# Eight-core macaron block: quantised weight shares tile 0's steps, scratch transfers are merged, value products run in pairs, and unread matmuls fill planned gaps

### What does this kernel compute?

```python
def quant(x, delta):                       # blocks of 32
    amax = max(abs(xb));  scale = exp2(floor(log2(amax)) - 2) * exp2(0.5 * tanh(4 * delta))
    xs = xb / scale;  q = sign(xs) * fp4_round(clip(abs(xs), 0, 6));  return scale * q
def ffn(x):                                # delta_act: one number, delta_w: one per block
    return quant(x, delta_act) @ quant(weight, delta_w).T + bias
def attn(x):                               # 16 heads of 8, causal, 512 tokens
    q, k, v = (split_heads(x @ W.T) for W in (Wq, Wk, Wv))
    return (softmax(mask(q @ k.T / sqrt(8))) @ v) @ Wo.T
x = x + 0.5 * ffn(layernorm(x))
x = x + attn(layernorm(x))
x = x + 0.5 * ffn(layernorm(x))
```

### What was edited?

There are four parts, and the constants of the plan (times, priorities, one look-ahead rule) are other ones too, so the order of the steps differs throughout.

1. The feed-forward weight is loaded into slot 0 of the array whose slot 1 holds tile 0, and the quantising steps of chunk 0 run over both. Thirteen weight steps of VectorE become three. Chunk 0's first feed-forward product uses the unsplit float32 weight, so the split is needed from chunk 1 on.
2. The first stage has four chunks (1, 1, 2 and 4 tiles) in place of five; the split and the saves keep five chunks. The scratch tensor and the stacks are laid out by chunk, so a chunk of two tiles is loaded by four transfers in place of eight. Two loads are issued by ScalarE.
3. Value products of tiles with one group of heads per block run two groups after one wait. Exp slots go from four to five.
4. Where the plan has TensorE idle for over 0.6 us, matmuls of 512 columns that nobody reads are put ahead of the step's own waits.

```diff
-WEIGHT_STEPS = 13
+WEIGHT_STEPS = 3
-TOP_UNITS, EXP_BANKS, SLOTS, OUTPUTS_KEPT = 2, 3, 4, 2
+IDLE_LEAST, IDLE_EACH = 0.6, 0.43
+TOP_UNITS, EXP_BANKS, SLOTS, OUTPUTS_KEPT = 2, 3, 5, 2
-FIRST_CHUNKS = [(0, 1), (1, 1), (2, 2), (4, 2), (6, 2)]
+FIRST_CHUNKS = [(0, 1), (1, 1), (2, 2), (4, 4)]
+SPLIT_CHUNKS = [(0, 1), (1, 1), (2, 2), (4, 2), (6, 2)]
+EITHER_QUEUE = [(0, 2), (0, 3)]
...
     def describe(self):
+            for part in range(1 + PARTS):
+                self.step("load", (c, part), "ACT" if (c, part) in EITHER_QUEUE else "SP", 0.75, [("save", c)])
...
     def ordered(self):
+            near = [node for node in ready if nodes[node]["engine"] == engine and start(node) <= first + PATIENCE]
+            node = max(near, key=lambda node: urge(node) - WAIT_COST * (start(node) - first))
...
+        self.idle, ended = {}, ENGINES_AT["PE"]
+        for node in items:
+            if nodes[node]["engine"] == "PE":
+                gap = self.began[node] - ended
+                early = self.began[node] < self.began["products", self.tops[1]]
+                if gap > IDLE_LEAST and (early or nodes[node]["use"] == TAKE or node[0] == "products"):
+                    self.idle[node] = int((gap - 0.2) / IDLE_EACH)
+                ended = self.ended[node]
...
-        scratch = nc.dram_tensor("qk_scratch", [TILES, 2, PARTS, D, P], bf16, kind="Internal").ap()
+        scratch = [nc.dram_tensor(f"qk_scratch{c}", [2, PARTS, D, n * P], bf16, kind="Internal").ap()
+                   for c, (_, n) in enumerate(SPLIT_CHUNKS)]
...
-                        sp.dma_start(k_stack[part_rows, i].rearrange("r h t -> r (h t)"),
-                                     scratch[i, 1].rearrange("n (d h) t -> d n (h t)", d=DH)).then_inc(k_loaded[i], 16)
+                        sp.dma_start(by_chunk(k_stack, part_rows, c),
+                                     scratch[c][1].rearrange("n (d h) t -> d n (h t)", d=DH)).then_inc(k_loaded[c], 16)
...
             for step, n in plan.steps_of("PE"):
+                for _ in range(plan.idle.get((step, n), 0)):
+                    if early:
+                        spare = TOP[TOP_UNITS - 1][:, 512:1024]
+                    else:
+                        spare = bank if ring is None else TOP[ring % TOP_UNITS][:, 0:512]
+                    mm(spare[:, 0:512].rearrange("p (n t) -> p n t", t=P), ones_bf[:],
+                       ident_bf[:].unsqueeze(1).to_broadcast([P, 4, P]))
...
+                elif step == "a_y" and n == 0:
+                    mm(bank[:, 0:D], ones_bf[:], bias_rhs[:])
+                    mm(bank[:, 0:D], xqT_whole[:], w_whole[:], start=False).then_inc(done(step, n), 1)
...
                 elif step == "pv":
+                    for g in range(each * pair, each * (pair + 1)):
```

More of the change, by code:

```diff
@@ L78 @@
-FIRST_ON_ACT, LAST_ON_ACT = (2, 3, 4), (0, 1, 2)
+FIRST_CHUNKS = [(0, 1), (1, 1), (2, 2), (4, 4)]
+SPLIT_CHUNKS = [(0, 1), (1, 1), (2, 2), (4, 2), (6, 2)]
+EITHER_QUEUE = [(0, 2), (0, 3)]
+FIRST_ON_ACT, LAST_ON_ACT = (2, 3), (0, 1, 2)
 ATTENTION = [0, 1, 2, 3, 5, 6, 7, 4]
 LAST_CHUNKS = [(0, 2), (2, 2), (5, 1), (6, 2), (4, 1)]
[L81 to L94, removed]
@@ L102, in __init__ @@
         self.per_batch, self.first, self.attention, self.last = per_batch, first_chunks, attention, last_chunks
-        self.first_of = {i: c for c, (i0, n) in enumerate(first_chunks) for i in range(i0, i0 + n)}
+        self.split_of = {i: c for c, (i0, n) in enumerate(SPLIT_CHUNKS) for i in range(i0, i0 + n)}
         self.nodes = {}
@@ L149, in normalised, with cold, owner, pv_groups @@
                 if not s.endswith("nmr")]
+    def cold(self, steps, c):
+        return [(s, e, 2.0 * fixed, 2.0 * each, use) if e == "PE" and c < COLD else (s, e, fixed, each, use)
+                for s, e, fixed, each, use in steps]
+    def owner(self, c):
+        return next(k for k, (i0, n) in enumerate(self.first) if i0 <= SPLIT_CHUNKS[c][0] < i0 + n)
+    def pv_groups(self, tile):
+        return max(2, self.block_groups(tile))
     def in_turn(self, steps):
@@ L162, in describe @@
             last = [self.step("act_factor", n, "DVE", 0.17, last, least=TANH_AT)]
[L163 to L166, removed]
+        turned = self.step("weight_T", 0, "PE", 0.45, [("weight", WEIGHT_STEPS - 1)], TAKE)
+        last = [self.step("weight_copy", 0, "ACT", 0.28, [turned], FREE, turned)]
         for n in range(SPLIT_STEPS):
-            last = [self.step("weight_split", n, "DVE", 0.28, last, FREE if n == 1 else None, turned[0] if n == 1 else None)]
+            last = [self.step("weight_split", n, "DVE", 0.2, last)]
         weights = last
-        self.also("weight", 4, ("act_factor", FACTOR_STEPS - 1))
         turned = self.step("wT", 0, "PE", 0.85, [], TAKE, least=WT_AT)
@@ L183, in describe @@
             steps = self.normalised(FIRST, c not in FIRST_ON_ACT)
+            steps = self.cold(steps, c)
+            if not c:
+                at = [s for s, *_ in steps].index("a_scaled")
+                wide = ("a_amax", "a_floor", "a_pow2", "a_inv", "a_scaled", "a_exponent", "a_rounder", "a_sum", "a_rounded")
+                steps = steps[:at] + [INV_FACTOR] + steps[at:]
+                steps = [(s, e, fixed + each * (s in wide), each, use) for s, e, fixed, each, use in steps]
             self.chain(steps, c, n, [], X_AT[c])
@@ L203, in describe @@
             for u in range(self.top_units(i)):
-                ready = [("load", (i, 0))] + [("load", (key, PARTS)) for key in range(i - t, i + 1)]
+                ready = [("load", (self.split_of[i], 0))]
+                ready += [("load", (c, part)) for c in sorted({self.split_of[key] for key in range(i - t, i + 1)})
+                          for part in range(1, 1 + PARTS)]
                 time = BANKS_EACH * (cols + groups * P) * 0.00043
@@ L225, in describe @@
                 self.step("mask", (i, b), "Pool", 0.12 + 0.52 * groups, [exps[-1]])
-                for g in range(groups * b, groups * (b + 1)):
-                    ready = [("mask", (i, b)), ("b_v_copy", self.first_of[i])]
-                    made = self.step("pv", (i, g), "PE", 0.05 + 0.22 * (t + 1), ready, None if g else TAKE, mode="columns")
+                each = self.pv_groups(i)
+                slots.append(("pv", (i, b * groups // each)))
+                if (b + 1) * groups % each == 0:
+                    pair = b * groups // each
+                    ready = [("mask", (i, b)), ("b_v_copy", self.split_of[i])]
+                    made = self.step("pv", (i, pair), "PE", 0.05 + each * 0.22 * (t + 1), ready, None if pair else TAKE, mode="columns")
                     pv_taken = pv_taken or made
-                slots.append(made)
             ready = [slots[-1]]
@@ L249, in describe @@
         for name, *_ in SPLITS:
-            self.in_turn([(name, c) for c in range(len(self.first))])
-        self.in_turn([("load", (i, part)) for i0, n in self.first for i in range(i0, i0 + n) for part in range(1 + PARTS)])
-        self.in_turn([("values_zero", n) for n in range(len(self.first))])
+            self.in_turn([(name, c) for c in range(len(SPLIT_CHUNKS))])
+        for engine in ("SP", "ACT"):
+            self.in_turn([node for c in range(len(SPLIT_CHUNKS)) for part in range(1 + PARTS)
+                          for node in [("load", (c, part))] if self.nodes[node]["engine"] == engine])
+        self.in_turn([("values_zero", n) for n in range(len(SPLIT_CHUNKS))])
         self.in_turn([("products", (i, u)) for i in self.attention for u in range(self.top_units(i))])
@@ L257, in describe @@
         self.in_turn([("mask", (i, b)) for i in self.attention for b in range(self.blocks(i))])
-        self.in_turn([("pv", (i, g)) for i in self.attention for g in range(NG)])
+        self.in_turn([("pv", (i, g)) for i in self.attention for g in range(NG // self.pv_groups(i))])
     def ordered(self):
@@ L301, in start, with urge @@
             return max([begin] + [open_at[bank] for bank in firsts.get(node, ())])
+        def urge(node):
+            return way[node] + nodes[node]["urgent"] + SOONER.get(node[0], 0.0)
         while ready:
@@ L305, in ordered @@
             assert first < math.inf, "no step can begin"
-            node = max((node for node in ready if start(node) == first), key=lambda node: way[node] + nodes[node]["urgent"] + SOONER.get(node[0], 0.0))
+            soonest = min((node for node in ready if start(node) == first), key=lambda node: -urge(node))
+            engine = nodes[soonest]["engine"]
+            near = [node for node in ready if nodes[node]["engine"] == engine and start(node) <= first + PATIENCE]
+            node = max(near, key=lambda node: urge(node) - WAIT_COST * (start(node) - first))
             what = nodes[node]
+            first = start(node)
             items.append(node)
@@ L440, in as_bf, with by_chunk, of_head, stretches @@
             return bank[:, 0:n * P // 2].bitcast(bf16)
```

(104 more changed lines are left out.)

238 lines of the change are left out of this document (134 added, 104 removed).

### What does the profiler show before the change?

How to read it: one execution, slowest core, us unless ns; L and a number is a source line. 1 busy time by engine, 2 the same in 40 slices (tenths; PEclk the granted TensorE clock), 3 DMA queues, 4 the chain that set the end, 5 groups by cost and what they waited for, 6 DMA issues and landing times.

```text
span 154.2 us, 4420 instructions; the slowest of 8 cores (150.0 to 154.2 us)
## 1 busy us (share of the span) xinstructions
PE 107.6 (70%) x1379; PEld 77.5 (50%) x1379; DVE 101.1 (66%) x269; ACT 77.6 (50%) x173; POOL 43.6 (28%) x109
## 2 busy tenths in 40 slices
PE   0020137758797783999999998999977987784023
PEld 0010025636485551666787875877756765653012
DVE  4448986784757694377778568549995487044871
ACT  3356303754475601335786983498842896722010
POOL 7053236022220432020435223053351331240300
PEclk9999999999999999557999999999999999999555
DMA  1387600136725737554100000000000000110001
GB/s 18 76 222 141 135 7 0 33 81 173 205 42 154 197 95 192 173 155 124 36 4 5 6 0 7 7 0 0 4 3 7 9 0 2 38 38 17 0 0 51
DMA packets 11798, 9.49 MB, mean 62 GB/s; under 512 B 7472, under 2 KB 10288, under 8 KB 11776
## 3 DMA queue, kind: packets, MB, share of 16 engines
q1 hardware_dynamic: 11488, 9.21, 22.9%
q10 hardware_dynamic: 288, 0.00, 0.1%
HBM read 5.64 MB, written 2.10 MB: 50 GB/s over the span
## 4 chain that ended last, share of the span: by engine, by line
PE 43%; DVE 15%; issue 13%; DMA 12%; SPq 6%; POOL 4%; ACT 4%; DVEq 1%; POOLq 0%; ACTq 0%
PE bank L885 26%; PE top L885 14%; DMA qk_scratch<-qk_parts 6%; DMA bias<-L_ffn_bias 5%; SPq L525 3%; DMA q_stack<-max_T 2%; PE bank L1023 2%; SPq L520 2%; DVE exponent L837 1%; DVE scaled L822 1%; DVE rounder L832 1%; POOL b_rstd L580 1%; DVE exponent L827 1%; ACT normed L650 1%; DVE inv L816 1%
## 5 line engine op out<-in xcount | busy, mean ns | idle before, releaser
L862 DVE TENSOR_REDUCE neg_max<-top 128x2 f32<-128x768 f32 (+3 forms) x44 | 48.2, 1123 | 18.9 <-PE top L885 18.7
L685 ACT ACTIVATE probs<-bank 128x512 f32<-128x512 f32 (+1 forms) x88 | 44.1, 561 | 21.3 <-PE bank L885 21.1
L885 PE MATMUL bank<-q_stack,k_stack 96*128 96x128 bf16 x320 | 27.8, 227 | 5.2 <-DMA q_stack<-max_T 4.1
L596 POOL TENSOR_SCALAR_AFFINE_SELECT probs<-probs 128x512 f32<-128x512 f32 (+2 forms) x22 | 18.6, 847 | 37.1 <-ACT probs L685 37.1
L885 PE MATMUL top<-k_stack,q_stack 96*128 96x512 bf16 (+3 forms) x128 | 26.6, 318 | 2.0 <-DVE neg_max L862 0.7
L885 PEld LDWEIGHTS bank<-q_stack,k_stack 96*128 96x128 bf16 x320 | 21.0, 102 | 9.9 <-issue 9.2
L885 PE MATMUL bank<-probs,values 128*32 128x128 f32 x640 | 23.3, 277 | 0.4 <-ACT o_T L618 0.3
L885 PEld LDWEIGHTS bank<-probs,values 128*32 128x32 f32 x640 | 15.9, 110 | 3.6 <-issue 1.1
L885 PE MATMUL top<-causal,ident_bf 128*128 128x128 bf16 (+2 forms) x88 | 15.0, 254 | 0.0
L885 PEld LDWEIGHTS top<-causal,ident_bf 128*128 128x128 bf16 x88 | 9.0, 104 | 7.7 <-issue 2.8
L885 PEld LDWEIGHTS top<-k_stack,q_stack 96*128 96x128 bf16 x128 | 9.7, 100 | 5.6 <-issue 4.5
(11 more groups left out here) (125 smaller groups left out, 159.1 us busy)
## 6 DMA issues: line engine op xcount, KB each, us to landing
q_stack<-qk_scratch SPq DMA_DIRECT2D x8, 288.0 KB
k_stack<-qk_scratch SPq DMA_DIRECT2D x24, 96.0 KB
qk_scratch<-qk_parts SPq DMA_DIRECT2D x3, 384.0 KB, 4.3
k_stack<-k_stack SPq DMA_DIRECT2D x1, 672.0 KB
q_stack<-q_stack SPq DMA_DIRECT2D x1, 672.0 KB
x_in<-L_attn_x SPq DMA_DIRECT2D x3, 128.0 KB, 5.5
qk_scratch<-qk_parts SPq DMA_DIRECT2D x2, 192.0 KB, 2.3
out<-x_in SPq DMA_DIRECT2D x3, 128.0 KB, 2.1
```

The lines of the kernel that those rows point to most:

```text
L596: G.affine_select(out=own, in_=own, compare_op=ALU.is_ge, fill=0.0, base=0, pattern=[[0, heads], [1, P]], channel_multiplier=-1).then_inc( ...
L685: nc.scalar.activation(probs[:, slot % SLOTS, j * width:(j + 1) * width], bank_of(step, n)[:, 0:width], ACT.Exp, scale=SCALE).then_inc(don ...
L862: V.tensor_reduce(by_head[:, j:j + BANKS_EACH, groups.start:groups.stop], by_bank[:, :, 0:len(groups) * width].rearrange("p b (g k) -> p b ...
L885: return nc.tensor.matmul(out, lhsT, rhs, start=start, stop=True, skip_group_check=True)
```

### What were the times without the change?

| | us |
|---|---|
| median of 3 runs (lowest to highest) | 156.01 (154.65 to 160.46) |
| the profiled execution | 155.75 |
| its span, slowest core (all cores) | 154.2 (150.0 to 154.2) |
| busy: TensorE matmul, VectorE | 107.6, 101.1 |
| busy: ScalarE, GpSimd | 77.6, 43.6 |
| instructions | 4420 |

### Did it help?

Run time went up by 5.8%.

| | before | after |
|---|---|---|
| median (lowest to highest), us | 156.32 (154.65 to 160.46) | 165.11 (164.0 to 167.07) |
| ratio | | 1.058, 95% interval 1.043 to 1.072 |
| the profiled execution, us | 155.75 | 167.07 |
| span of the slowest core (all cores), us | 154.2 (150.0 to 154.2) | 165.5 (156.5 to 165.5) |
| busy: TensorE matmul, VectorE, us | 107.6, 101.1 | 124.4, 98.8 |

The kernel became slower by 5.8%; the forecast was 149.5 us.

What follows compares the result with a forecast made beforehand. Around 60 us the kernel was taken as bound by TensorE and the transfers feeding it. The terms 1.5 + 3 + 1.8 + 0.4, nearly 6.7 us, took 156.0 to about 149.5 us, range 145.0 to 154.5.

Steps and rivals of the forecast that it cites:

- Merged loads let the max rows come 1.5 us sooner: Around 60 us: 32 load issues become 20, SyncE has 14 fewer at about 0.64 us; max rows perhaps 1.5 us sooner.
- new first-stage chunk of four tiles: First stage: one chunk of four tiles instead of two of two delays its first half, saves instructions; taken as even.
- If unread matmuls keep the clock up, about 3 us come back: From 64 to 74 us: roughly 10 us of half-clock work shrink to a little over 5; VectorE lets about 3 through.
- Ten VectorE instructions less: about 1.8 us: Quantised weight, 12 to 20 us: ten VectorE instructions of about 0.28 us go, tile 0's grow; about 1.8 us saved.
- A higher clock in the last 11 us: 0.4 us: Last 11 us, at clock 0.50: TensorE works only 2.07 us, so at most 0.5 us back; 0.4 in the sum.
- Paired value products, taken as even: Value products run in pairs: said to change waits only, with no time counted in the sum.
- The way to slower: Unread matmuls before real ones, merged loads holding up first products: some 3 us lost, 159 us; 0.09 slower by over 2%.

### Why was the prediction wrong?

The main cause: a transfer of 12 KB on which the third tile's attention scores hang, that tile's row maxima (its "max rows"), was issued when about 2.1 MB of loads for the last four tiles had just been issued, and landed 11.00 us later on the slowest core. Its last packet moved 8.0 to 10.4 us after the issue, depending on the core; before, 1.7 to 2.4 us after it, and TensorE took up the scores without a wait. Now it waits 4.30 to 5.42 us for them. The stage between the third and the fourth tile's maxima went from 10.9 to 18.7 us (medians over the cores), nearly the whole of the 8.1 us by which the median span grew. With only the loads of the last two tiles moved behind that transfer, the stage took 12.5 us and the kernel 1.028 times the time before, in place of 1.058.

Point by point:

- **Merged loads let the max rows come 1.5 us sooner.** This step failed, in sign and size. The forecast read the wait of 2.65 us for the second tile's max rows, and that wait did go, on all cores; the next such transfer, the third tile's, came late instead, and the stage around it grew by 7.8 us. I counted SyncE's issues, at 0.64 us each, as a cost on the path. They had also paced the loads: four issues took 2.9 us for a tile's 576 KB, which is about 200 GB/s (576 KB / 2.9 us), and the DMA engines move 99 to 197 GB/s in the windows from 64 to 80 us. With merged loads SyncE issues up to twice that rate (1,152 KB by four issues), and what wasn't moved yet stood in front of the next small transfer, whose first packet moved 9.5 us after its issue on the slowest core. Merged transfers alone, put into the kernel before, made it 1.023 times as long (1.011 to 1.035): the first tile's max rows took 8.16 us, where before they were issued at 47.15 and used at 50.47.
- **The order of SyncE's issues, which the forecast left out.** Merging isn't all of it: with the transfers cut by tile again in the changed order, the ratio stayed at 1.055. The changed order is at fault too. The saves of the last four tiles are issued together at 57.76 us, where before they stood apart at 50.41 and 56.80, and seven of their eight merged loads come ahead of the third tile's max rows, where before the last tile's came behind. The forecast took the new first-stage chunk of four tiles as even; whether that chunk or the plan's other constants put the saves together, no run separates.
- **If unread matmuls keep the clock up, about 3 us come back.** No run shows these 3 us. The half clock itself was there: before the change the slowest core's granted clock is 0.50 from 64 to 68 us and 1.00 from 72 to 76, as the two times of one pair of products in the earlier trace rows have it. After the change it fell to 0.50 again, behind a wait of about 5 us (before, an earlier one of 2.65) that the plan had not foreseen, so it had put none of these matmuls into it. Without all 48 of them the kernel took 166.13 us, beside 165.11 with them. In the changed kernel's trace a clock of 0.50 (80 to 84 us) follows the wait, and full clock (1.00 from 86 to 90 us) returns after some 6 us of work: the same four products take 1.06 us at 83.20 and 0.60 at 85.23, and the work began at 78.77. That they would have kept the clock up through the wait was the forecast's assumption; none of them ran in it, so no run tests it there.
- **Ten VectorE instructions less: about 1.8 us.** Nearly right at its place (1.5 us) and lost behind it. VectorE adds the first tile's first residual at 19.01 us, before at 20.47, and is busy 98.8 us in all, before 101.1. But the first products start at 40.2 us, before at 38.2 (medians), behind a wait of 4.33 us on the slowest core for the loads of the first tile, whose last two are now issued by ScalarE, at 33.66 and 35.10 us, the last behind two of the second tile's (33.91 and 34.77). Putting them in front of those moved the first products to 39.5 us and the kernel by nothing that its ratio shows (1.022 beside 1.028).
- **A higher clock in the last 11 us: 0.4 us.** The clock there rose to 0.75 from 0.50, and the last stage got no shorter: 38.6 us with the unread matmuls, 38.5 without them.
- **Paired value products, taken as even.** No run isolates them.
- **The way to slower.** I named unread matmuls ahead of real ones, and merged loads that hold up the first products, for 3 us. Taking these matmuls out gained nothing, so the first is not it. The second came near: merged loads were part of it, but what they held up was the third tile's max rows, and the loss was 8 us. I had the 3.56 us of the earlier max rows in front of me, and did not ask what else would be in flight when the next ones were issued.

What stays open: with the loads of the last two tiles moved the kernel is still 2.8% over the one before. In the medians, 1.6 us lie between the third and the fourth tile's maxima (12.5 against 10.9) and 1.2 us behind the last maxima (38.6 against 37.4); the medians of the stages add up to 153.1 us and not to the median span of 155.2, so they do not settle it. The last part differs by more among the cores of one kernel, and before the change it goes with the clock: it takes 37.2 to 37.4 us on the five cores whose clock is 1.00 in the first 13 us of it, and 39.6 and 39.8 us on the two where it is 0.75 there. On the changed kernel's slowest core, with 40.5 us, the clock is 0.78 from 134 to 144 us. No run isolates why.

### What carries over to other kernels?

Before merging transfers, look at what small transfer follows them and who waits for it. The time of the issues was a useful brake here (four took 2.9 us for 576 KB before the change): once it is gone, order the issues by when their data is needed, and keep large loads for later behind the small ones for now. Another issuing engine did not help here (12.09 us in place of 11.00). When a change removes one wait, price the next transfer of the same kind too. Compare the rate at which bytes are issued with the rate at which the windows show them moved.

### What did the runs show of the hardware?

- A transfer of 12 KB took 12.09 us when issued by ScalarE and 11.00 us when issued by SyncE, each behind loads that were all SyncE's. Issued by ScalarE, its 48 packets were in another queue than the loads' and moved in between theirs, spread over 5.3 us; in SyncE's queue the first of them moved 9.5 us after the issue, and all of them within 0.9 us. Issued by ScalarE, the first still moved only 6.2 us after its issue, and no run here tells what held it.
- With the loads of two tiles issued 0.9 us behind the small transfer (64.31 against 63.44, on one core) and not before it, its last packet had moved 1.8 us after its issue, and 1.7 to 3.2 us over the eight cores; before the change it was 1.7 to 2.4. What was issued later hardly slowed here what was issued first.
- The granted clock that the page before shows for its first 34 us, 9 tenths, is not borne out by its matmuls: the same three products of the feed-forward weight take 0.53 us at 28.09 us and 0.33 us at 38.43. On the changed kernel's slowest core these three take 0.33 us at 34.57, where its trace has a clock of 1.00, and 0.53 at 23.94, where it has 0.50.
